# Image 1's gate ahead of image 0's centring, squares and lower bounds on VectorE, another bank for the sums, and fewer filler products

## The diff under test

Image 1's gate products stand ahead of image 0's centring on TensorE. Both images are now copied from PSUM and squared on VectorE (image 0's square was on ScalarE), and both lower bounds are on VectorE (image 1's was on GpSimd). The three first reciprocals stand earlier on VectorE. Image 1's sums over the channels go to bank 2 in place of bank 3, which brings a wait ahead of the loop, since that bank is one of image 0's. Filler products between gate and loop go from 8 to 5, in the tail from 6 to 4 after another placing. The last first-layer product of image 1's MLP stands ahead of image 0's second layer.

```diff
@@ -231,7 +231,7 @@
         wpair = sb("wpair", [DIM, PAIRS])
         wrec = sb("wrec", [128, PAIRS * GC + PAIRS])
         band = sb("band", [128, 2, PAIRS, len(NEAR), HALF])
-        zc = sb("zc", [DIM, PIX])
+        zc = sb("zc", [DIM, IMGS, PIX])
         zq = sb("zq", [DIM, IMGS, PIX])
         zr = sb("zr", [DIM, IMGS, PIX])
         zx = sb("zx", [DIM, IMGS, PIX])
@@ -259,7 +259,7 @@
             b_qk b_kn b_qn b_v b_q b_kh b_kb b_ka b_kp b_va b_s b_mx b_sub b_exp b_pt b_pta b_ptd b_sums b_ln b_rs b_o b_ao b_pb b_pbs b_pr b_h
             c_sq c_var c_ln c_rs c_xn d_f1 d_g d_f2 d_x1 d_clip d_int d_gt d_qn d_hi d_lo diag_made
             f_c f_y f_pool g_mm g_cmb g_log g_lgs f_s
-            h_c h_zc h_sq h_sq_act h_var h_ln h_rs h_g h_xm h_sum h_put h_s1 h_s1r h_nx h_init rec0 r0
+            h_c h_zc h_sq h_var h_ln h_rs h_g h_xm h_sum h_put h_s1 h_s1r h_nx h_init rec0 r0
             j_back j_z2 j_c j_sq j_var j_ln j_rs j_yn j_zb k_bias k_bf k_fold k_f1 k_g k_f2 k_out""".split()
         names += [f"{n}{j}" for j in range(IMGS) for n in """rec_four rec_two ln_four ln_two y_four y_two tu_four tu_two
             nu_four nu_two cv_four cv_two hp_four hp_two hsum lns hrec hn_four hn_two""".split()]
@@ -308,7 +308,7 @@
         VAR_A, VAR_C = (6, 7), (0, 2)
         F1, F2 = ((1, 3, 4), (6, 7, 0)), (5, 6)
         TAPS, GATE, BIAS = (5, 4), 7, 5
-        LN1, PUT, PUT_SUM = (3, 4), (5, 6), (7, 3)
+        LN1, PUT, PUT_SUM = (3, 4), (5, 6), (7, 2)
         SUM = (6, 7)
         BACK, LN2 = (0, 3), (1, 4)
         K1, K2, FILL = ((2, 0, 6), (5, 3, 7)), (1, 4), 2
@@ -374,9 +374,6 @@
                 w_out = band[:, 0, c].rearrange("p n (s o) -> p (n s) o", o=GC)
                 nc.gpsimd.tensor_tensor(w_out, w_out, wrec[:, c * GC:c * GC + GC].unsqueeze(1)
                                         .to_broadcast([128, len(NEAR) * SLOTS, GC]), ALU.mult).then_inc(S["w_norm"], 1)
-
-            pool.wait_ge(S["h_g"], 2)
-            nc.gpsimd.tensor_scalar(zx[:, 1], zx[:, 1], v(V_B1), EPS, ALU.add, ALU.max).then_inc(S["h_xm"], 1)
 
         @block.scalar
         def _(act):
@@ -479,8 +476,6 @@
             convolved(0)
             convolved(1)
             gated(0)
-            act.wait_ge(S["h_c"], 1)
-            nc.scalar.square(zq[:, 0], bank[LN1[0]][0:DIM, 0:PIX]).then_inc(S["h_sq_act"], 1)
             gated(1)
 
             load_functions(act, LN_EXP_SET)
@@ -762,31 +757,31 @@
                 dve.wait_ge(S["g_log"], j + 1)
                 nc.vector.tensor_copy(lgs[:, j:j + 1], bank[GATE][0:DIM, 8 + j:9 + j]).then_inc(S["g_lgs"], 1)
 
+            first_reciprocal(0)
             extremes(0)
-            first_reciprocal(0)
+            first_reciprocal(1)
             combined(0)
-            first_reciprocal(1)
+            first_reciprocal(2)
             logits(0)
             nc.vector.tensor_scalar(wf1, wf1, v(V_G2), None, ALU.mult).then_inc(S["k_fold"], 1)
             extremes(1)
             combined(1)
             logits(1)
-            first_reciprocal(2)
-
-            dve.wait_ge(S["h_c"], 2)
-            nc.vector.tensor_copy(zc[:, :], bank[LN1[1]][0:DIM, 0:PIX]).then_inc(S["h_zc"], 1)
-            dve.wait_ge(S["h_zc"], 1)
-            nc.vector.tensor_tensor(zq[:, 1], zc[:, :], zc[:, :], ALU.mult).then_inc(S["h_sq"], 1)
+
+            for j in range(IMGS):
+                dve.wait_ge(S["h_c"], j + 1)
+                nc.vector.tensor_copy(zc[:, j], bank[LN1[j]][0:DIM, 0:PIX]).then_inc(S["h_zc"], 1)
+                dve.wait_ge(S["h_zc"], j + 1)
+                nc.vector.tensor_tensor(zq[:, j], zc[:, j], zc[:, j], ALU.mult).then_inc(S["h_sq"], 1)
 
 
             def normalised_input(j):
 
                 dve.wait_ge(S["h_rs"], j + 1)
-                nc.vector.scalar_tensor_tensor(out=zx[:, j], in0=zc[:, :] if j else bank[LN1[0]][0:DIM, 0:PIX], scalar=v(V_G1), in1=zr[:, j],
+                nc.vector.scalar_tensor_tensor(out=zx[:, j], in0=zc[:, j], scalar=v(V_G1), in1=zr[:, j],
                                                op0=ALU.mult, op1=ALU.mult).then_inc(S["h_g"], 1)
-                if j == 0:
-                    dve.wait_ge(S["h_g"], 1)
-                    nc.vector.tensor_scalar(zx[:, 0], zx[:, 0], v(V_B1), EPS, ALU.add, ALU.max).then_inc(S["h_xm"], 1)
+                dve.wait_ge(S["h_g"], j + 1)
+                nc.vector.tensor_scalar(zx[:, j], zx[:, j], v(V_B1), EPS, ALU.add, ALU.max).then_inc(S["h_xm"], 1)
 
             def placed_input(j):
 
@@ -1138,7 +1133,7 @@
                 nc.tensor.matmul(bank[LN1[j]][0:DIM, 0:PIX], centre_mat, zs[:, j], start=True, stop=True).then_inc(S["h_c"], 1)
 
             def variance(j):
-                pe.wait_ge(S[("h_sq_act", "h_sq")[j]], 1)
+                pe.wait_ge(S["h_sq"], j + 1)
                 nc.tensor.matmul(bank[LN1[j]][0:DIM, PIX:2 * PIX], mean_mat, zq[:, j], start=True, stop=True).then_inc(S["h_var"], 1)
 
             pe.wait_ge(S["diag_made"], 1)
@@ -1157,21 +1152,20 @@
             pe.wait_ge(S["d_x1"], IMGS)
             for j in range(IMGS):
                 cleared(PUT[j], PAIRS * OCOL)
-            centred(0)
+            keep_busy(1, PUT[1], PIX)
             pe.wait_ge(S["g_lgs"], 1)
             gate(1)
-            keep_busy(1, PUT[1], PIX)
             gate_logits(1)
-            variance(0)
-            keep_busy(2, PUT[1], PIX)
-            centred(1)
+            centred(0)
             pe.wait_ge(S["g_lgs"], IMGS)
             cleared(PUT_SUM[0], OCOL)
+            centred(1)
+            pe.wait_ge(S["r0"], PAIRS)
+            cleared(PUT_SUM[1], OCOL)
+            variance(0)
+            keep_busy(1, PUT[1], PIX)
+            variance(1)
             keep_busy(3, PUT[1], PIX)
-            variance(1)
-            keep_busy(2, PUT[1], PIX)
-            pe.wait_ge(S["h_g"], 1)
-            cleared(PUT_SUM[1], OCOL)
 
             def put_sum(j):
 
@@ -1201,6 +1195,8 @@
             for j in range(IMGS):
                 put_sum(j)
                 put_input(j)
+
+            pe.wait_ge(S["h_s1"], IMGS)
 
             def correlations_and_sums():
                 correlate(0, 0)
@@ -1259,25 +1255,21 @@
             to_channels(0)
             keep_busy(1, FILL)
             to_channels(1)
-            keep_busy(1, FILL)
             centred_sum(0)
-            keep_busy(1, FILL)
             centred_sum(1)
             squares_mean(0)
-            keep_busy(1, FILL)
             squares_mean(1)
-            keep_busy(2, FILL)
+            keep_busy(3, FILL)
             pe.wait_ge(S["k_fold"], 1)
             pe.wait_ge(S["j_yn"], 1)
             for m in range(MT):
                 widen(0, m)
             pe.wait_ge(S["j_yn"], 2)
-            for m in range(MT - 1):
+            for m in range(MT):
                 widen(1, m)
             for m in range(MT):
                 mm = narrow(0, m)
             mm.then_inc(S["k_f2"], 1)
-            widen(1, MT - 1)
             for m in range(MT):
                 mm = narrow(1, m)
             mm.then_inc(S["k_f2"], 1)
```

## The program it belongs to

```python
x = window_attention_and_mlp(x)                 # 16 images, 96 channels, 16x16 pixels
x = depthwise_3x3(round_to_fixed(x))
# gate: three poolings of each channel, two small products
logits = concat([avg @ W1.T, einsum(mx, W2_1) * W2_2, mn @ W3.T]) @ Wfc.T
x = sigmoid(logits[:, :, None, None] + x)
# the last layer
x_norm = layernorm_cf(x, g1, b1)                # over channels
xin = maximum(x_norm, EPS)
xin = xin / maximum(xin.sum(axis=1), EPS)
h = full(1 / 96)
for _ in range(25):
    recon = conv2d(h, wt, groups=6)
    h = h * conv2d(xin / maximum(recon, EPS), wp, groups=6)
    h = h / maximum(h.sum(axis=1), EPS)
y = x + h
y = y + gelu(layernorm_last(y, g2, b2) @ w_fc1 + b_fc1) @ w_fc2 + b_fc2
```

## Where the time went without the edit

| what | value |
|---|---|
| time, median of 3 | 205.72 us (205.28 to 206.12) |
| profiled execution | 205.45 us, span of its slowest core 203.7 us |
| cores | 202.1 to 203.7 us, granted TensorE clock 1.0 on all |
| TensorE busy | 190.2 us (93%) |
| VectorE busy | 146.0 us (72%) |
| ScalarE busy | 104.9 us (52%) |
| GpSimd busy | 12.7 us (6%) |
| one iteration of the loop | 5.78 us (chain that ended last) |

### One profiled run, no edit

The page is one execution under the profiler, slowest core; times in us unless marked ns, Lnnn a source line. Parts: engine busy times, 40 slices in busy tenths (PEclk is TensorE's granted clock), DMA queues, the critical chain, the costliest instruction groups (busy, mean ns, idle before and its releaser), DMA issues.

```text
span 203.7 us, 12959 instructions; the slowest of 8 cores (202.1 to 203.7 us)
## 1 busy us (share of the span) xinstructions
PE 190.2 (93%) x5920; PEld 161.6 (79%) x5920; DVE 146.0 (72%) x611; ACT 104.9 (52%) x359; POOL 12.7 (6%) x24
## 2 busy tenths in 40 slices
PE   8979999998999999999999999999999999999994
PEld 6746778767888888888888889888888888888763
DVE  1499877668777777787777777877777778877421
ACT  2477575360555445445555454455554544555282
POOL 5180610001000000000000000000000000000000
PEclk9999999999999999999999999999999999999999
DMA  2691000000000000000000000000000000000001
GB/s 73 129 286 27 5 0 2 3 0 6 3 3 2 0 0 0 0 0 0 2 2 0 0 0 0 0 2 0 0 0 0 0 2 0 2 0 3 3 0 39
DMA packets 1489, 3.01 MB, mean 15 GB/s; under 512 B 288, under 2 KB 800, under 8 KB 1472
## 3 DMA queue, kind: packets, MB, share of 16 engines
q1 hardware_dynamic: 1360, 2.69, 5.1%
q10 hardware_dynamic: 112, 0.11, 0.2%
HBM read 2.60 MB, written 0.20 MB: 14 GB/s over the span
## 4 chain that ended last, share of the span: by engine, by line
PE 63%; ACT 12%; issue 12%; DVE 6%; DMA 3%; POOL 2%; POOLq 1%; SPq 0%; DVEq 0%
PE image L1084 25%; PE image L1065 20%; PE sums L1099 9%; ACT ry L498 4%; ACT ry L496 4%; DVE hf L840 3%; ACT sums L504 3%; DMA vec<-in_vec 2%; ACT sums L502 2%; DMA wrow<-in_wrow 2%; PE image L1257 1%; POOL kb L360 1%; PE image L942 1%; PE image L1252 1%; PE sums L942 1%
## 5 line engine op out<-in xcount | busy, mean ns | idle before, releaser
L1065 PE MATMUL image<-hf,band 64*64 64x64 f32 x2352 | 60.7, 221 | 7.2 <-DVE hf L840 7.2
L1065 PEld LDWEIGHTS image<-hf,band 64*64 64x64 f32 x2352 | 51.9, 134 | 12.4 <-DVE hf L840 10.5
L1084 PE MATMUL image<-nf,band 64*64 64x64 f32 x2400 | 57.7, 221 | 0.0
L1084 PEld LDWEIGHTS image<-nf,band 64*64 64x64 f32 x2400 | 52.1, 134 | 1.8
L496 ACT ACTIVATE ry<-image 128x162 f32<-128x162 f32 (+1 forms) x96 | 26.2, 273 | 39.6 <-PE image L1065 38.1
L814 DVE SCALAR_TENSOR_TENSOR rt<-image,ry 128x162 f32<-128x162 f32 (+1 forms) x96 | 27.0, 281 | 20.6 <-ACT ry L498 18.1
L1099 PE MATMUL sums<-hf,con 128*64 128x64 f32 x600 | 33.1, 234 | 0.1
L498 ACT ACTIVATE ry<-ry 128x162 f32<-128x162 f32 (+1 forms) x96 | 29.3, 305 | 3.0
L840 DVE SCALAR_TENSOR_TENSOR hf<-sums,hf 128x128 f32<-128x128 f32 (+1 forms) x100 | 25.3, 254 | 6.0 <-ACT sums L504 5.4
L833 DVE SCALAR_TENSOR_TENSOR hf<-image,hf 128x128 f32<-128x128 f32 (+1 forms) x100 | 25.4, 254 | 5.8 <-PE image L1084 5.7
L1099 PEld LDWEIGHTS sums<-hf,con 128*64 128x64 f32 x600 | 23.6, 136 | 6.9 <-DVE hf L833 0.3
(11 more groups left out here) (188 smaller groups left out, 159.5 us busy)
## 6 DMA issues: line engine op xcount, KB each, us to landing
band<-in_band SPq DMA_DIRECT2D x1, 768.0 KB, 9.7
con<-in_con SPq DMA_DIRECT2D x1, 504.0 KB, 6.2
w<-in_w SPq DMA_DIRECT2D x1, 336.0 KB, 10.8
w<-in_w SPq DMA_DIRECT2D x1, 288.0 KB, 9.8
xw<-in_xw SPq DMA_DIRECT2D x1, 192.0 KB, 3.5
x<-in_x SPq DMA_DIRECT2D x1, 192.0 KB, 10.6
out<-out_t SPq DMA_DIRECT2D x2, 96.0 KB, 1.7
wqkv<-in_wqkv ACTq DMA_DIRECT2D x1, 108.0 KB, 3.7
```

The costliest lines, as they stand in the source:

```text
L1065: mm = nc.tensor.matmul(outer(out, dy, dx), band[rows, 1, c, n], square(hf[rows, j, c]), start=(n == 0), stop=(n == len(NEAR) - 1), skip_g ...
L1084: mm = nc.tensor.matmul(square(out), band[rows, 0, q, n], outer(nf[rows, j, q], dy, dx), start=(n == 0), stop=(n == len(NEAR) - 1), skip_g ...
```

## Measured

New time over old: 0.9961, so close to no change.

The kernel after takes 204.97 us (median of 10 runs, 204.46 to 205.82) against 205.72 us; the ratio is 0.9961 with a 95% interval of 0.9949 to 0.9973, so 0.75 us is gone. The profiled execution took 204.85 us. In some executions one die of the chip runs at a lower granted clock and takes longer (215.81 us in one of the kernel before); ratios and mean spans leave those out.

The account below looks back on a forecast made before the run. Two stretches outside the unchanged 25 iterations were priced by the engine chain without slack, VectorE's from gate to loop and the load-to-TensorE chain in the tail: 205.72 + 0.15 - 0.5 = 205.4 us, range 204.5 to 206.1.

Parts of the forecast that it names:

- VectorE's chain gets 0.15 us longer: Gate to loop: image 1's scaling 0.25 us sooner and the moved lower bound's 0.39 us give 0.15 us longer.
- Image 1's scaling was to start 0.25 us sooner: Gate to loop, VectorE: with fewer fillers, image 1's scaling starts at about 44.75 instead of 45.00 us.
- The lower bound was to hold VectorE for 0.39 us: Gate to loop: the bound leaves GpSimd (1.14 us) and costs VectorE 0.35 us, 0.39 with its start.
- TensorE's wait for GpSimd is not the binding one: Gate to loop: VectorE works gapless from 45.00 to 48.64 us, so 0.8 us saved on TensorE's wait is worth nothing.
- The wait ahead of the loop costs nothing: Just ahead of the loop: the new wait ends before VectorE's chain releases the sums, costing nothing.
- gains nothing: Gate to loop: image 0's variance queues behind image 1's centring; first logarithm gains nothing, maybe 0.1 us later, right behind the load.
- The tail's 0.5 us: Tail: without fillers between the centrings the function load comes about 0.5 us sooner; the tail gains 0.5 us.
- this came 0.26 us sooner (5.30 to 5.04 us on the slowest cores), not 0.35: Tail: the MLP's first product, at 195.64 us before, starts about 0.35 us sooner, behind three fillers.
- The wait of 0.15 us for the first activation: Tail, MLP: moving one product of image 1 ahead takes away a 0.15 us wait for the first activation.
- The rival of a falling clock: Loop's start: fewer fillers halve the clock, one 5.8 us iteration takes some 2 us longer, 207.4 us; slower had 0.04.

Follow-up runs that it names:

- the gate part: The kernel after with the tail of the kernel before, against the kernel before: 205.32 us, ratio 0.9974 (0.9956 to 0.9993).
- the tail part: The kernel before with the tail of the kernel after, against the kernel before: 205.38 us, ratio 0.9984 (0.9969 to 0.9999).
- second comparison: The kernel after, unchanged, timed again beside the kernel before: 205.15 us, ratio 0.9973 (0.9950 to 0.9996).

## Looking back

### Why the prediction was right in its total and wrong in its parts

Predicted were 205.4 us and no change by more than half a per cent; measured were 204.97 us, a ratio of 0.9961 (0.9949 to 0.9973). The time lies in the range of 204.5 to 206.1 us, and the direction of the small gain was right. The forecast had -0.35 us made of +0.15 from the gate to the loop and -0.5 in the tail; the traces have -0.25 and -0.28. The two errors, 0.40 too slow and 0.22 too fast, cancel in part, and the range is 1.6 us wide: that the total came out was partly luck.

Times "from the mark" are counted from the start of ScalarE's pass over image 0's convolved output. A correlation is the 48 products of TensorE that begin an image's update in the loop, the sums are its products over the channels.

The main cause of the gain: both stretches stand on a chain that no other work covers, and in both the change lets image 1's work start sooner, by taking away fillers that stood in front of it and, between gate and loop, by putting its gate ahead of image 0's centring. There VectorE starts to scale image 1 0.36 us sooner, the lower bound that moved to VectorE takes about 0.25 us of it back, and 0.13 us more comes from a second update that no longer waits for TensorE. Changed alone, the gate part took 205.32 us (ratio 0.9974, 0.9956 to 0.9993) and the tail part 205.38 us (0.9984, 0.9969 to 0.9999), and their stages shrank by 0.25 and 0.28 us, the same on every core to 0.03 us.

- **"VectorE's chain gets 0.15 us longer" was the step that failed, in its sign.** It had two terms and one conclusion. Image 1's scaling was to start 0.25 us sooner: it came 0.36 us sooner. The order of gate and centring is 0.14 us of that (with the centring put back in front, 9.22 instead of 9.07 us from the mark); the rest goes with the fillers: between the sigmoid's end and image 1's centring lay 0.26 us before (41.53 to 41.79) and 0.06 after (40.31 to 40.37), and two of them put back in the new order cost 0.40 us, since there their turn comes later. The lower bound was to hold VectorE for 0.39 us: it takes 0.35, but the next operation starts 0.27 us behind its start (44.09 and 44.36 us in the kernel after), so the chain has 0.27 (with the bound back on GpSimd the first sums came 0.24 us sooner). No row gives the 0.04 us that the forecast added for its start. Together that is -0.36 + 0.27 = -0.09 us, and the first sums came 0.12 us sooner, where the forecast had 0.15 us later.
- **"TensorE's wait for GpSimd is not the binding one" was half wrong.** Up to the first update of the factors, at 48.64 us in the kernel before, VectorE does work without a gap, as forecast. But the forecast went on from there by a merged row of the timeline, two updates with 0.66 us together, read as work without a gap. After the change the same two take 0.42 us. Taken singly the kernel before has them so:

```profile
L833 DVE SCALAR_TENSOR_TENSOR hf<-image,hf x2: 225/258/292, 48.6 to 49.1; 128x128 f32<-128x128 f32 x1, 128x64 f32<-128x64 f32 x1
```

  The columns are shortest, median and longest in ns, then the first and the last start. The first takes 292 ns from 48.64 us, the second starts only at 49.1: it waited for the correlation that began on TensorE at 47.88 us and ended at 49.04, late because TensorE had waited for GpSimd's 1.14 us. In the kernel after the correlation starts 0.35 us sooner against the mark and no longer holds it; the row shrinks by 0.24 us. It is worth 0.13 us: from the first sums to image 1's first correlation it took 0.63 us (13.42 to 14.05 from the mark) and takes 0.50 (13.30 to 13.80), and with the bound put back on GpSimd it took 0.63 again.
- **"The wait ahead of the loop costs nothing" was wrong by its size, and right in the sum for another reason.** TensorE waits 0.77 us there. The first sums came no later for it (13.30 us from the mark against 13.42), since they wait for VectorE; but the same pause lets TensorE's next instructions arrive before it enters the loop. With the bound put back on GpSimd, the pause is gone and the stretch to the loop 0.11 us shorter, and yet the kernel took 205.79 us, ratio 0.9993 (0.9976 to 1.0011), with a mean span 0.61 us above that of the kernel after. With a pause of 0.8 us added to that variant its loop took 141.18 us, against 141.98 and 141.83 in two executions without. Four packets of instructions, 16384 bytes each, arrive around the first two passes; the first of them landed 0.22 to 0.96 us ahead of image 1's first correlation without the pause, 1.44 to 1.68 with it, and 1.29 to 1.99 in the kernel after. So moving the bound costs 0.11 us up to the loop and saves 0.65 to 0.9 us behind it (141.83 less 141.18 and 141.98 less 141.08 us), and the forecast had nothing of this.
- **The first logarithm "gains nothing"**: right in its time. It starts 7.25 us behind the mark before and 7.27 after (42.83 less 35.58, 41.77 less 34.50), but it does not run right behind the load, as forecast; it comes 0.16 us behind the end of the load: it waits for image 0's variance product, which starts at 41.06 us, behind image 1's centring on TensorE (40.37) and VectorE's copy and square of image 0, which end at 41.00.
- **The tail's 0.5 us was mis-sized: 0.28.** The function load comes 0.48 us sooner (5.66 to 5.18 us behind the products back to channels), as forecast. But the load was not what set the first product of the MLP: this came 0.26 us sooner (5.30 to 5.04 us on the slowest cores), not 0.35, right behind three fillers. The wait of 0.15 us for the first activation does not exist: with the one product put back behind image 0's second layer, the stretch from the first product of the MLP to the last addition stayed at 5.46 us. The weight load had shown a wait, the products behind it ran back to back.
- **The rival of a falling clock** did not come: the granted clock was 1.0 on all cores of the profiled execution of the kernel after, with five filler calls less in the two stretches. What it would have cost was not measured.

What stays open: the slowest-core time fell by 0.75 us by the first comparison, the two stretches account for 0.53. In a second comparison the mean span of the cores fell by 202.92 - 202.29 = 0.63 us, uncertain by about 0.09. What lies between, if anything, would be in the first two passes of the loop, whose time varies by up to 1 us from core to core; the runs do not resolve it. Image 0's square on VectorE, the earlier reciprocals and the other bank were not changed alone. Of the 0.36 us by which image 1's scaling came sooner, the order of gate and centring (0.14) and the shorter gap ahead of image 1's centring (0.20) leave 0.02 for them.

### What to carry to other kernels

A filler is only free where its turn ends before the next real operand arrives: look in the timeline at the end of the releasing operation and the start of the product behind the filler, and count the gap. Do not read a merged row as work without a wait; compare its sum with the times of the single instructions. And before a queue is packed tighter ahead of code with thousands of small products, look at its first passes on every core, and at when the packets of instructions land: a pause that looks like a loss can be the time in which the next instructions arrive.

### What the runs showed that was not expected

TensorE can stand still with all operands there, because its next instructions have not arrived. In the kernel before and after, the second pass through the loop took 5.8 to 6.7 us by core where later ones take 5.78; with image 1's lower bound back on GpSimd, and so no pause right ahead of the loop, the first took 5.77 to 7.17 us too, and the longest interruptions of its products were 0.7 us. With a pause of 0.8 us ahead of the loop the first pass took 5.77 or 5.78 us again on seven of eight cores. TensorE takes some 45 products a microsecond here (48 in 1.1 us), each with a weight load of its own. In the eleven profiles of this case 78 waits of over 0.15 us in these two passes have no releaser in the profile, and each ends 1.24 to 1.57 us behind the end of one of the four packets of instructions, 16384 bytes each, that the trace has for queue q8 there. The supply itself was not varied, only when TensorE comes to need it.

All of these waits lie in code that TensorE runs for the first time: the products ahead of the loop's `Fori` and its first trip, ahead of the branch back. The last of the four packets lands between 0.1 us before and 0.6 us behind the first product after that branch; from there q8 moves no packet until 2 us ahead of the products back to channels, and TensorE has no wait of this kind over 0.07 us, on any core of any profile. For the kernel after, slowest core, this is where the longest stands; the first product behind the branch starts at 58.06 us:

```profile
55.07 0.30 PE L1060 MATMUL image<-hf,band 64*64 64x64 f32 x8
56.07 0.58 PE L1060 MATMUL image<-hf,band 64*64 64x64 f32 x24 [0.70 <-issue]
```

The Trainium skill, in "Runtime: NRT & Kernel Launch", section "Instruction fetch mechanics", has instructions streamed to each engine in blocks of 16 KiB, and says that a taken branch whose target is outside the window forces a fetch before execution goes on. On the block the profile agrees for q8: 9 packets of instructions with 0.15 MB over the whole execution, 16384 bytes each in the trace; the other instruction queue, q14, moved 8 packets of 8192 bytes. On the branch no run here shows such a wait: the branch back forces no fetch, and the waits stand ahead of it.

```profile
q8 instruction: 9, 0.15, 0.3%
```

The Trainium skill, in "ScalarE: Activation LUTs", section "What ACT_TABLE_LOAD costs", gives about 1283 ns for a load of a function table; the trace agrees with 1.28 us in each kernel. It adds 1380 ns of drain to every switch, and here the trace differs: in the kernel before the load ends at 42.82 us (41.54 + 1.28) and the logarithm starts at 42.83; in the kernel after the load starts at 40.33 us, 0.53 us behind the start of a sigmoid of 0.51 us.
